# Attention on eight cores: the maxima unit of a step is issued behind the scores and the high product, in front of the low product

## The chip, the cores and the metric

One Trainium2 chip, eight cores. Every core runs the same program on its own half of one batch element (512 of 1024 rows; 4 elements, 2 cores each); the cores exchange nothing. The metric is the device time of the slowest core, in microseconds.

## The reference, cut to what matters

```python
x = x + xattn(layernorm(x), ctx, ctx, mask, ...)    # x 4x1024x512, ctx 4x1601x512
x = x + ffn(layernorm(x), w_gate, w_up, w_down)     # FP4 block quantisation, silu(gate)*up, down

def xattn(q_in, k_in, v_in, key_mask, ...):         # 16 heads of 64
    qw = (q_in @ Wq + bq).reshape(B, M, 16, 64)
    kw = (k_in @ Wk + bk).reshape(B, N, 16, 64)
    vw = (v_in @ Wv + bv).reshape(B, N, 16, 64)
    a = einsum('bmhd,bnhd->bhmn', qw, kw) / 8
    a = softmax(where(key_mask, a, -inf))
    return einsum('bhmn,bnhd->bmhd', a, vw).reshape(B, M, 1024) @ Wo + bo
```

## The kernel before

The program has four parts, one after the other: `project` (layer norm, projections of queries, keys and values, packing of the FP4 weights), `attend`, `project_out` and `ffn`. Values that a matmul takes are split in two parts, a rounded high part and the low rest, and the products of the parts are added. The change lies in `attend` alone.

`attend` goes through 16 heads of 13 tiles of 128 keys (KEYS is 1601, KT 13), 208 steps `e`, with all 512 queries of the core in the free dimension. The work of a tile:

- **Scores** (TensorE, lines 908 and 909): two matmuls of 128 by 512 into one of three banks `s_bank`. One row pair of the second carries the negative maximum of each query, so that the scores arrive with the maximum subtracted.
- **Exponent** (ScalarE, lines 991 and 993): the exponential twice, once rounded into `p_hi` (ring of 8), once in place in the bank.
- **Low part** (VectorE, line 1024, `low`): the bank minus `p_hi`, into `p_lo` (ring of 5). It frees the score bank (`lo_made`).
- **High product** (TensorE, line 919, `weigh_high`) of `p_hi` and the values, into `o_bank`, and **low product** (line 929, `weigh_low`) of `p_lo` and the values, into `l_bank`. The low product runs two steps behind, at the end of a head one; so the last step of a head (number 12) has two of them, and step 1 of a head has none.
- **Sums** (GpSimd, lines 845 and 849): the `p_hi` tiles of a head are added up for the softmax's denominator; line 834 adds the value bias to a finished head.

Beside this runs the work for other heads, which shares two banks, `c_bank` (`shared`, and the list `beside`):

- **Maxima units** of a later head: one product of queries and keys (128 queries by 512 keys, line 230), and on VectorE the maximum over its row (line 240). A head has 13 units: twelve such and a narrow last one for the 66 columns left of all four query tiles (four matmuls, line 233; maximum on line 242). Five units of head 1 are made in `project`; its other eight stand in steps 0 to 4. From head 2 on every step has one unit, until step 186. With steps numbered within a head from 0 to 12, a head's units lie in step 5 to step 4 of the next head: the narrow one in step 4. Behind it VectorE joins the maxima (line 245).
- **turn_max**, in step 6: the transpose of the joined maxima (line 949) and two small VectorE instructions (lines 1036, 1038) that make the rows which SP's `place_max` then copies to the queries by DMA.
- **out**, in step 5: the output product of the head before (lines 953 to 956, twelve pairs of weight load and matmul with small outputs), and on VectorE the reciprocal and the scaling (lines 1042 and 1044).

What sets the order is the program order of each engine. VectorE does in step `e`: `low(e)`, the output of step `e - 1` if there is one, then the units and the transpose of step `e`. TensorE does in step `e` what the loop at the end of its block says, which the change edits: first a unit (not where the step is number 6, `TURN_AT`), then `scores(e + 2)`, `weigh_high(e)`, the rest of `beside[e]`, and the low products of `low_at[e]`.

The waits that matter on TensorE: `scores(e + 2)` waits for `low(e - 1)` (three score banks); `shared(use)` waits until VectorE has freed the bank of `use - 2` (two banks, `c_freed`); `weigh_high(e)` waits for the first exponential of tile `e`, `weigh_low` for its low part. VectorE waits in `low(e)` for the second exponential, in a unit for its product (`c_filled`).

Of the kernel before, what the change touches and what calls it, by code (L numbers as in the profile page):

```python
# [29 lines left out]
KT = -(-KEYS // P)  # L30
# [691 lines left out]
def attend(nc, q_parts, k_parts, v_parts, bv, wo, o_all, wo_raw, front, ident):  # L722
# [11 lines left out]
    UNITS_END, TURN_AT, OUT_AT = 5, 6, 5  # L734
    ROW = DH + 2

    def pooled(h):
        return KT if h < HEADS - 1 else KT - 4

    def summed_by(h, t):  # L740

        return sum(pooled(i) for i in range(h)) + max(t + 1, 2)
# [16 lines left out]
    beside, use = {}, 0  # L759
# [9 lines left out]
    with ExitStack() as ctx:  # L769
# [40 lines left out]
        def key_b_query_c(h):  # L810

            return 32 * (h // HEAD_RING + 1) - (16 if h % HEAD_RING < 2 else 0)

        def key_a_queries(h):
            return 80 * (h // HEAD_RING + 1) - (48 if h % HEAD_RING < 2 else 0)
# [80 lines left out]
        @block.tensor  # L896
        def _(pe):
            def scores(e):
                h, t = divmod(e, KT)
                par, keys = h % HEAD_RING, slice(t * P, (t + 1) * P)  # L900
                tiles = heads[par]
                if t == 0:
                    pe.wait_ge(kq_loaded[par], key_a_queries(h))
                    pe.wait_ge(*front.placed(h))
                if e >= S_RING:
                    pe.wait_ge(lo_made, e - S_RING + 1)
                bank = s_bank[e % S_RING]
                nc.tensor.matmul(bank[:], tiles.key_a[:, keys], tiles.query_a[:], start=True, stop=False)  # L908
                nc.tensor.matmul(bank[:], tiles.key_b[:, keys], tiles.query_b[:], start=False, stop=True  # L909
                                 ).then_inc(scored, 1)  # L910

            def weigh_high(e):
                h, t = divmod(e, KT)
                if t == 0:
                    pe.wait_ge(v_loaded[h % HEAD_RING], 16 * (h // HEAD_RING + 1))
                    if h >= O_RING:
                        pe.wait_ge(o_copied, h - O_RING + 1)
                pe.wait_ge(hi_made, e + 1)
                nc.tensor.matmul(o_bank[h % O_RING][:], heads[h % HEAD_RING].val[:, t, 0:2 * DH],  # L919
                                 p_hi[e % HI_RING][:], start=(t == 0), stop=(t == KT - 1)).then_inc(hi_weighed, 1)  # L920

            def weigh_low(e):
                h, t = divmod(e, KT)
                if t == 0 and h >= 1:
                    pe.wait_ge(l_copied, h)
                pe.wait_ge(lo_made, e + 1)
                if t >= pooled(h):
                    nc.tensor.matmul(l_bank[0:ROW, :], sum_only[:], p_hi[e % HI_RING][:], start=False, stop=False)
                nc.tensor.matmul(l_bank[0:ROW, :], heads[h % HEAD_RING].val[:, t, DH:DH + ROW], p_lo[e % LO_RING][:],  # L929
                                 start=(t == 0), stop=(t == KT - 1)).then_inc(lo_weighed, 1)  # L930

            def shared(use, kind, h, what):
                bank, par = c_bank[use % C_RING], h % HEAD_RING
                if kind == "max" and what == UNITS[0]:
                    pe.wait_ge(kc_loaded[par], key_b_query_c(h))
                    if h < HEAD_RING:
                        pe.wait_ge(front.cleared, CLEARS * (h + 1))
                if kind == "turn_max":
                    pe.wait_ge(max_joined, h)
                if kind == "out":  # L940
                    pe.wait_ge(o_copied, h + 1)
                    pe.wait_ge(l_copied, h + 1)
                    pe.wait_ge(summed, summed_by(h, pooled(h) - 1))
                if use >= C_RING:
                    pe.wait_ge(c_freed, use - C_RING + 1)
                if kind == "max":
                    last = front.unit_product(bank, heads[par], what)
                elif kind == "turn_max":
                    last = nc.tensor.transpose(bank[0:XT, 0:P], front.nmax[:], ident[:])
                else:  # L950
                    for qt in range(XT):
                        rows, at = slice(qt * P, (qt + 1) * P), qt * ROW
                        nc.tensor.matmul(bank[:, at:at + ROW], o_raw[h % 2][:, rows], halves[:], start=True, stop=False)
                        nc.tensor.matmul(bank[:, at:at + ROW], o_low[h % 2][0:ROW, rows], ident[0:ROW, 0:ROW],
                                         start=False, stop=False)
                        last = nc.tensor.matmul(bank[:, at + DH:at + ROW], acc[h % 2][:, rows], ones[:],
                                                start=False, stop=True)
                last.then_inc(c_filled, 1)

            pe.wait_ge(front.queried, 7 * 16)  # L960
            for e in range(AHEAD):
                scores(e)
            for e in range(TILES):
                if e == 1:
                    pe.wait_ge(consts, 5)
                todo = list(beside[e])
                if todo and todo[0][1] == "max" and e % KT != TURN_AT:
                    shared(*todo.pop(0))
                if e + AHEAD < TILES:
                    scores(e + AHEAD)  # L970
                weigh_high(e)
                for item in todo:
                    shared(*item)
                for low in low_at[e]:
                    weigh_low(low)
            for low in low_at[TILES]:
                weigh_low(low)
            for item in last_work:
                shared(*item)
# [711 lines left out]
```

## Time and profile before

| | us |
|---|---|
| three timed runs | 690.61, 701.60, 705.92 (median 701.6) |
| profiled execution, its own time | 690.44 |
| its span on the slowest core (core 6) | 688.6 |
| spans of the eight cores | 682.0 to 688.6 |
| TensorE matmul busy, all of the span | 627.0 (91%) |
| VectorE busy | 550.5 (80%) |
| ScalarE busy | 346.9 (50%) |
| GpSimd busy | 470.9 (68%) |

`attend` lies between some 213 and 517 us of the span. In the rows, PE is TensorE's matmuls, PEld its weight loads, DVE is VectorE, ACT ScalarE and POOL GpSimd. A matmul is shown from the start of its slot to its modelled end, so consecutive matmuls overlap in the rows; consecutive VectorE instructions overlap a little too.

### The profile page before, as it was taken

What the parts mean: (1) busy time and instruction counts of PE and PEld (TensorE: products, weight loads), DVE (VectorE), ACT (ScalarE), POOL (GpSimd) and SP (SyncE); (2) the same over time, 40 slices, a digit from 0 to 9 for tenths busy, and PEclk for the clock granted to TensorE, in tenths of its full rate; (3) what the DMA queues carried; (4) which work ended last, traced back from release to release, by engine and by line L of the source; (5) the groups of instructions that cost most, each with busy time, mean ns of one, the idle gap of its engine ahead of it and who ended that gap; (6) DMA issues with size and microseconds to landing.
All of it is one profiled execution on the core that took longest, in us unless ns stands there. A gap on an engine that the chain in (4) does not pass through costs nothing. (4 is left out here: it accounts for less than half of the span.)

```text
span 688.6 us, 9738 instructions; the slowest of 8 cores (682.0 to 688.6 us)
## 1 busy us (share of the span) xinstructions
PE 627.0 (91%) x3136; PEld 521.0 (76%) x3136; DVE 550.5 (80%) x1007; ACT 346.9 (50%) x636; POOL 470.9 (68%) x409
## 2 busy tenths in 40 slices
PE   4989899879986999999999999999998975899997
PEld 4989788657764677777777777777766874799996
DVE  3299599998875988888888999888747989867675
ACT  4243222232314877777778787777865251222221
POOL 2028486486855998888888888888856564865752
PEclk9999999998998999999999999999998997999999
DMA  7978867678798956566676655663202000000001
GB/s 177 325 246 234 311 221 284 222 236 319 227 260 229 211 125 136 133 132 151 152 153 153 152 124 133 130 139 86 100 24 77 1 0 0 1 1 1 1 1 61
DMA packets 63461, 97.62 MB, mean 142 GB/s; under 512 B 6065, under 2 KB 43058, under 8 KB 63410
## 3 DMA queue, kind: packets, MB, share of 16 engines
q1 hardware_dynamic: 61122, 88.34, 47.7%
q0 software_dynamic: 2288, 8.66, 4.3%
q8 instruction: 25, 0.41, 0.3%
q14 instruction: 26, 0.21, 0.1%
HBM read 63.87 MB, written 32.00 MB: 139 GB/s over the span
## 5 line engine op out<-in xcount | busy, mean ns | idle before, releaser
L849 POOL TENSOR_TENSOR att_acc<-att_acc,att_p_hi 128x512 f32<-128x512 f32 x172 | 221.3, 1286 | 34.6 <-ACT att_p_hi L991 13.5
L991 ACT ACTIVATE att_p_hi<-att_s_bank 128x512 fp32r<-128x512 f32 x208 | 125.0, 601 | 63.5 <-PE att_s_bank L909 58.5
L1024 DVE TENSOR_TENSOR att_p_lo<-att_s_bank,att_p_hi 128x512 fp32r<-128x512 f32 x208 | 140.1, 674 | 12.7 <-ACT att_s_bank L993 11.8
L993 ACT ACTIVATE att_s_bank<-att_s_bank 128x512 f32<-128x512 f32 x208 | 125.2, 602 | 0.0
L240 DVE TENSOR_REDUCE front_pmax<-att_c_bank 128x1 f32<-128x512 f32 x175 | 117.7, 673 | 8.6 <-PE att_c_bank L230 8.5
L465 POOL TENSOR_TENSOR proj_a<-proj_a,proj_magic 128x1024 f32<-128x1024 f32 (+1 forms) x19 | 40.0, 2103 | 68.5 <-DVE proj_magic L657 68.4
L525 PE MATMUL proj_obank<-proj_w_hi,front_arena 128*128 128x512 f32 x208 | 68.3, 405 | 2.1 <-DVE front_stage L688 2.1
L525 PE MATMUL proj_obank<-front_arena,proj_w_hi 128*128 128x384 f32 (+2 forms) x224 | 60.9, 354 | 6.6 <-DVE front_stage L690 6.6
L908 PE MATMUL att_s_bank<-front_arena 128*128 128x512 f32 x143 | 59.0, 413 | 6.2 <-PEq L309 5.2
L909 PE MATMUL att_s_bank<-front_arena 128*128 128x512 f32 x143 | 57.1, 399 | 0.0
L919 PE MATMUL att_o_bank<-att_p_hi,front_arena 128*128 128x512 f32 x143 | 56.7, 396 | 0.0
L929 PE MATMUL att_l_bank<-att_p_lo,front_arena 128*66 128x512 f32 x143 | 55.9, 403 | 0.0
L230 PE MATMUL att_c_bank<-front_arena 128*128 128x512 f32 x115 | 47.1, 411 | 4.3 <-DVE front_pmax L240 4.3
L525 PEld LDWEIGHTS proj_obank<-proj_w_hi,front_arena 128*128 128x128 f32 x208 | 40.1, 193 | 12.2 <-DVE front_stage L688 2.6
L525 PEld LDWEIGHTS proj_obank<-front_arena,proj_w_hi 128*128 128x128 f32 x224 | 42.7, 197 | 7.8 <-DVE front_arena L611 3.6
L588 ACT ACTIVATE front_stage<-proj_obank,proj_bk 128x384 fp32r<-128x384 f32 (+2 forms) x32 | 18.8, 593 | 46.6 <-DMA dram_k_parts<-front_stage 42.8
L525 PE MATMUL proj_obank<-proj_w_lo,front_arena 128*128 128x512 f32 x104 | 41.8, 402 | 0.0
L586 ACT ACTIVATE front_stage<-proj_obank 128x512 fp32r<-128x512 f32 x26 | 15.1, 598 | 49.2 <-DMA dram_v_parts<-front_stage 28.2
L525 PE MATMUL proj_obank<-front_arena,proj_w_lo 128*128 128x384 f32 (+2 forms) x112 | 39.5, 352 | 0.0
L908 PEld LDWEIGHTS att_s_bank<-front_arena 128*128 128x128 f32 x143 | 27.5, 192 | 15.8 <-issue 6.9
L1477 POOL TENSOR_TENSOR kept_hidden<-kept_hidden,ffn_magic 128x384 f32<-128x384 f32 (+1 forms) x16 | 15.0, 941 | 34.7 <-DVE ffn_magic L1609 34.7
L230 PEld LDWEIGHTS att_c_bank<-front_arena 128*128 128x128 f32 x115 | 22.0, 192 | 17.2 <-DVE front_pmax L240 8.0
(234 smaller groups left out, 1603.2 us busy)
## 6 DMA issues: line engine op xcount, KB each, us to landing
dram_v_parts<-front_stage SPq DMA_DIRECT2D x26, 512.0 KB, 3.5
front_arena<-dram_k_parts SPq DMA_DIRECT2D x33, 400.5 KB, 6.6
front_arena<-dram_v_parts SPq DMA_DIRECT2D x11, 832.0 KB, 9.6
dram_k_parts<-front_stage SPq DMA_DIRECT2D x16, 384.0 KB, 3.9
proj_a<-in_w_gate_up POOLq DMA_DIRECT2D x11, 512.0 KB, 7.0
front_arena<-dram_q_parts SPq DMA_DIRECT2D x36, 128.0 KB, 7.4
att_val<-dram_v_parts SPq DMA_DIRECT2D x5, 832.0 KB, 9.4
dram_q_parts<-front_stage SPq DMA_DIRECT2D x8, 512.0 KB, 9.6
```

The source lines that it names most:

```text
L230: return nc.tensor.matmul(bank[:], tiles.query_c[:, qt * P:(qt + 1) * P], tiles.key_b[:, c * self.WIDE:(c + 1) * self.WIDE], start=True, s ...
L240: return self.nc.vector.tensor_reduce(self.pmax[h % 2][:, qt, c:c + 1], bank[:], AX.X, ALU.max)
L465: nc.gpsimd.tensor_tensor(slot, slot, mag, ALU.add).then_inc(snapped, 1)
L525: last = nc.tensor.matmul(bank[:, 0:n], lhs, rhs, start=(k == 0 and s == v == 0), stop=(k == DK - 1 and s == 1))
L849: nc.gpsimd.tensor_tensor(acc[h % 2][:], acc[h % 2][:], p_hi[e % HI_RING][:].bitcast(F32), ALU.add).then_inc(summed, 1)
L908: nc.tensor.matmul(bank[:], tiles.key_a[:, keys], tiles.query_a[:], start=True, stop=False)
L909: nc.tensor.matmul(bank[:], tiles.key_b[:, keys], tiles.query_b[:], start=False, stop=True).then_inc(scored, 1)
L919: nc.tensor.matmul(o_bank[h % O_RING][:], heads[h % HEAD_RING].val[:, t, 0:2 * DH], p_hi[e % HI_RING][:], start=(t == 0), stop=(t == KT - ...
L929: nc.tensor.matmul(l_bank[0:ROW, :], heads[h % HEAD_RING].val[:, t, DH:DH + ROW], p_lo[e % LO_RING][:], start=(t == 0), stop=(t == KT - 1) ...
L991: nc.scalar.activation(p_hi[e % HI_RING][:], s_bank[e % S_RING][:], ACT.Exp, scale=DH ** -0.5).then_inc(hi_made, 1)
L993: nc.scalar.activation(s_bank[e % S_RING][:], s_bank[e % S_RING][:], ACT.Exp, scale=DH ** -0.5).then_inc(exped, 1)
L1024: nc.vector.tensor_tensor(p_lo[e % LO_RING][:], s_bank[e % S_RING][:], p_hi[e % HI_RING][:].bitcast(F32), ALU.subtract).then_inc(lo_made, 1)
```

## The change

TensorE no longer takes a unit in front of the scores. Everything that stands in `beside[e]` is issued behind the high product, the unit first, and in front of the low products. The other engines' programs stay as they are.

```diff
             for e in range(TILES):
                 if e == 1:
                     pe.wait_ge(consts, 5)
-                todo = list(beside[e])
-                if todo and todo[0][1] == "max" and e % KT != TURN_AT:
-                    shared(*todo.pop(0))
                 if e + AHEAD < TILES:
                     scores(e + AHEAD)
                 weigh_high(e)
-                for item in todo:
+                for item in beside[e]:
                     shared(*item)
                 for low in low_at[e]:
                     weigh_low(low)
```

## Rows read from the trace of the kernel before

**Rows 1.** The page, its head: the span.

```profile
span 688.6 us, 9738 instructions; the slowest of 8 cores (682.0 to 688.6 us)
```

**Rows 2.** Busy time by stretch, 245 to 489 us, with its columns.

```profile
core 6: us, PE busy (x) PEld busy (x) DVE busy (x) ACT busy (x) POOL busy (x), PEclk, DMA share, GB/s
...
245.00:489.00 244.00, 238.27 (x1210) 186.86 (x1211) 215.74 (x403) 190.44 (x364) 210.88 (x171) 1.00 0.59 130
```

**Rows 3.** Waits, 250 to 480 us: total us, times, longest.

```profile
DVE att_inv L1042 <- PE att_c_bank L956: 17.4, 12, 1.5
...
PEld att_c_bank L230 <- DVE front_pmax L240: 9.7, 12, 0.8
DVE front_pmax L240 <- PE att_c_bank L230: 6.9, 12, 0.6
...
PEld att_s_bank L908 <- DVE att_p_lo L1024: 2.0, 11, 0.2
```

**Rows 4.** Timeline of VectorE: start, us, line, instruction [idle before].

```profile
263.93 0.18 DVE L1042 RECIPROCAL att_inv<-att_c_bank 128x4 f32<-128x4 f32 x1 [1.47 <-PE att_c_bank L956]
...
387.37 0.68 DVE L1024 TENSOR_TENSOR att_p_lo<-att_s_bank,att_p_hi 128x512 fp32r<-128x512 f32 x1
...
391.55 0.42 DVE L242 TENSOR_REDUCE front_pmax<-att_c_bank 128x4 f32<-128x264 f32 x1
...
...
393.29 0.68 DVE L1024 TENSOR_TENSOR att_p_lo<-att_s_bank,att_p_hi 128x512 fp32r<-128x512 f32 x1
395.38 0.18 DVE L1042 RECIPROCAL att_inv<-att_c_bank 128x4 f32<-128x4 f32 x1 [1.42 <-PE att_c_bank L956]
...
396.60 0.69 DVE L240 TENSOR_REDUCE front_pmax<-att_c_bank 128x1 f32<-128x512 f32 x1 [0.57 <-PE att_c_bank L230]
...
397.72 0.67 DVE L1024 TENSOR_TENSOR att_p_lo<-att_s_bank,att_p_hi 128x512 fp32r<-128x512 f32 x1
...
399.51 0.67 DVE L240 TENSOR_REDUCE front_pmax<-att_c_bank 128x1 f32<-128x512 f32 x1
...
403.70 0.67 DVE L1024 TENSOR_TENSOR att_p_lo<-att_s_bank,att_p_hi 128x512 fp32r<-128x512 f32 x1
```

**Rows 5.** Timeline of TensorE's matmuls.

```profile
388.90 0.40 PE L929 MATMUL att_l_bank<-att_p_lo,front_arena 128*66 128x512 f32 x1
...
390.33 0.53 PE L233 MATMUL att_c_bank<-front_arena 128*128 128x66 f32 x4
...
391.24 0.40 PE L919 MATMUL att_o_bank<-att_p_hi,front_arena 128*128 128x512 f32 x1
...
392.62 0.33 PE L953 MATMUL att_c_bank<-att_halves,att_o_raw 128*128 128x66 f32 x2
...
396.18 0.39 PE L230 MATMUL att_c_bank<-att_key_b,att_query_c 128*128 128x512 f32 x1
...
397.35 0.50 PE L230 MATMUL att_c_bank<-att_key_b,att_query_c 128*128 128x512 f32 x1 [0.44 <-DVE front_pmax L240]
...
399.76 0.39 PE L230 MATMUL att_c_bank<-att_key_b,att_query_c 128*128 128x512 f32 x1
...
400.91 0.39 PE L230 MATMUL att_c_bank<-att_key_b,att_query_c 128*128 128x512 f32 x1
```

**Rows 6.** Timeline of TensorE's weight loads.

```profile
388.09 0.19 PEld L908 LDWEIGHTS att_s_bank<-front_arena 128*128 128x128 f32 x1 [0.25 <-DVE att_p_lo L1024]
...
397.34 0.19 PEld L230 LDWEIGHTS att_c_bank<-att_key_b,att_query_c 128*128 128x128 f32 x1 [0.81 <-DVE front_pmax L240]
```

**Rows 7.** Busy time by stretch, columns as in rows 2, three stretches.

```profile
210.00:215.00 5.00, 1.18 (x3) 1.02 (x4) 0.17 (x1) 1.28 (x1) 1.11 (x9) 0.71 1.03 332
215.00:220.00 5.00, 4.69 (x14) 3.22 (x12) 3.25 (x6) 3.94 (x8) 4.81 (x7) 0.60 0.35 80
...
235.00:240.00 5.00, 5.00 (x23) 3.83 (x22) 4.91 (x9) 4.63 (x11) 4.57 (x5) 1.00 1.04 225
```

## The prediction, made before the changed kernel was run

> **What bounds the kernel now.** First the page: the span is 688.6 us on the slowest core [rows 1]. The times show 690.44 us for this profiled execution, so 1.8 us lie around the span. The sum below starts from 690.4. The three timed runs (690.6, 701.6 and 705.9) have their lowest beside it and a median 11 us higher; I forecast for a run like the profiled one.
>
> Next the stretches. From 245 to 489 us attention runs with maxima units in every step, and there TensorE is busy 238 of 244 us at a granted clock of 1.00 [rows 2]. That looks like a kernel bound by TensorE, but busy overlaps: a 512-column matmul is shown with 0.39 us and the next begins 0.23 us after it. From one maxima unit to the next TensorE takes 1.15 us (399.76 to 400.91, five matmuls) [rows 5]. VectorE has two instructions per step, the low part and the maximum; from 397.72 to 403.70 it starts ten of them, 0.598 us each, so 1.20 us a step [rows 4]. VectorE is the slower one, and in the timeline it has no idle time from 396.60 until the same place of the next head but for two waits. One is the reciprocal, which waits 1.42 us for the output product of the head before (until 395.38). The other is the maximum at 396.60, which waits 0.57 us. They repeat in every head: the waits view has them 12 times each between 250 and 480 us, 17.4 and 6.9 us [rows 3]. So a head lasts VectorE's work plus these two waits: from the reciprocal at 263.93 to that at 395.38 are seven heads of 18.78 us [rows 4].
>
> I number the 13 steps of a head 0 to 12. The output product is issued in step 5, the maxima's transpose in step 6, the narrow last unit (four 66-column matmuls, L233) in step 4.
>
> **The change part by part.** It adds and removes no instruction. It issues 173 of the 190 maxima units later: those of the steps numbered 6 (14 of them) and the second ones of three early steps stand there already. A unit is one weight load and one matmul (the narrow one four of each); none issues a DMA, and no wait of SP or GpSimd is moved. TensorE's cycle was unit, two score matmuls, high product, low product. Now it is scores, high product, unit, low product. The scores of tile e+2 wait for the low part of tile e-1, because three score banks rotate; behind that wait now stands the unit of step e as well.
>
> *What it gives.* Once per head, in step 7, the unit's weight load waits 0.81 us for the bank that VectorE frees late [rows 6]; the scores behind it will no longer wait. I cost the gain at nothing. VectorE reaches its low part at 397.72 with its inputs long there, and works without a gap from there [rows 4]. Scores that come earlier only lie longer in their bank. The bounds of this item are 0 and the whole 0.81.
>
> *What it costs.* Take a step in which the scores wait for a low part. Today's example: the low part starts at 387.37, the weight load that waits for it at 388.09 [rows 4, 6]; after two score matmuls and the high product the slot of the low product comes at 388.90 [rows 5]. That is 1.53 us after the low part's start. With the change, the unit stands in just this slot. VectorE takes a unit's result 0.42 us after its slot when it waits for it (396.18 to 396.60) [rows 4, 5]. So the unit is ready 1.95 us after that low part began, while VectorE, three instructions on, wants it after 3 x 0.60 = 1.80. VectorE is 0.15 us late. The delay doesn't come in every step: the low part of the next tile ran ahead of the delay, so the next unit is just in time. It is a loop over two steps, low part, scores, high product, unit, maximum, next low part: 1.95 + 0.60 = 2.55 us instead of 2.40.
>
> One head, from the low part of step 7 at 397.72, which nothing in the change moves:
> - Step 8: 397.72 + 1.95 = 399.67 instead of 399.51 [rows 4]: 0.16 late. TensorE would be ready for these scores at 397.9, so it does wait. Step 9: on time.
> - Steps 10 and 12: 0.15 each.
> - Step 12 has two low products. To the next unit TensorE has six slots, 6 x 0.23 = 1.38 instead of VectorE's 1.20: 0.18 late in step 0 of the next head.
> - Step 1 (no low product) on time. Step 2: 0.15. Step 3 on time.
> - Step 4, the narrow unit: its four matmuls last 0.53 [rows 5], its result is there 0.56 after its slot, not 0.42: 0.15 + 0.14 = 0.29 late.
> - Steps 5 and 6: call X the start of the narrow maximum (391.55 today). Its slot is X - 0.56, and TensorE spends 0.45 on it (390.33 to the high product at 391.24, less two slots). Low product X - 0.11, scores X + 0.12, high product X + 0.58, unit X + 0.81, output product X + 1.04. From the output product's first matmul to the reciprocal are 2.76 us (392.62 to 395.38): X + 3.80, today X + 3.83 [rows 4, 5]. The long wait shrinks by 0.03 relative to X and swallows the small delay of the unit of step 5 (after the low part of step 6, at 393.29 today, VectorE has 1.42 us of it).
>
> Sum of a head: 0.16 + 0.15 + 0.15 + 0.18 + 0.15 + 0.29 - 0.03 = 1.05 us, period 19.83. Units stand in every step from step 5 of head 0 to step 4 of head 14: 14 such stretches, 14 x 1.05 = 14.7 us. The first five steps and the 21 after the last unit I put at nothing. **690.4 + 14.7 = 705.1 us.**
>
> Bounds of the 0.15: the result is taken at the earliest when the matmul's 0.39 us are over [rows 5], 0.03 sooner in six places (0.87 a head, 12 us, 702.6). At the latest, with the 0.50 that the unit after a wait lasts at 397.35 [rows 5], 0.08 later in six places (1.53 a head, 21 us, 711.8). I take 0.42, the row in which VectorE really waited for such a unit. The 0.18 and the 0.14 stand on counted slots alone; if neither comes, the low end is 0.32 x 14 = 4.5 us lower, 698. GpSimd doesn't become the bound: it is busy 211 of 244 us [rows 2], and heads grow longer. No loaded tile becomes due sooner.
>
> *The clock.* It stays 1.00 through 245 to 489 us although TensorE stands for 0.81 us once per head [rows 2, 6]; it was 0.60 in 215 to 220 us, after five us with 1.18 us of work, and 1.00 from 235 to 240 [rows 7]. The Trainium skill ("TensorE: Matmul & The Clock Gate", "A second HAM failure mode: psum-queue depth-cycling") says that frequent tiny idle moments between groups of matmuls, as a rotation of PSUM banks makes them, can send the clock back and forth between its two levels. The change makes just such moments more frequent. The rows so far speak for a clock that stays, so this is a rival and no term of the sum.
>
> **The rivals.**
> - *No change, 690.4 us.* VectorE stays the pace and the unit reaches it in time. This decides itself at 1.80 us: if the slot comes 0.15 us sooner after the low part than today's 1.53, nothing is late. For it: in most steps the scores don't wait today (11 times, 2.0 us between 250 and 480 [rows 3]). Against it: that is because the unit ahead of them fills the time; without it TensorE arrives nearly 0.5 us too early.
> - *Not slower but faster, 679.1 us.* TensorE is the real pace, and the 0.81 us that it stands in each head come back ([rows 3] have 12 of them, 9.7 us): 14 x 0.81 = 11.3. It needs VectorE's waits for the output product to shrink as much. For it: TensorE's product is what both long waits of VectorE end on. Against it: the scores of step 9 that it would bring forward go to VectorE work that has no gap.
> - *The clock falls, 734 us.* In 215 to 220 us, at 0.60, 14 matmuls were made; in 235 to 240, at 1.00, it was 23 [rows 7]. Nine slots of 0.23 are 2.1 us per fall; one fall per head, 14 x 2.1 = 29, beside the 14.7. Against it: rows 2 and 6.
>
> **How the numbers follow.** The loop over two steps: 0.79, with its own range of 698 to 712. No change: 0.13. Faster by TensorE's stall: 0.05. The clock: 0.03. A measurement of this kernel tells about 2% from no change, which is 13.8 us, to 704.2. The forecast lies hardly above that, and its share beyond is put at two thirds: 0.53, with the clock 0.56 for slower by over 2%. Within 2%: 0.26 of the forecast's share, 0.13 and 0.03 of the others, 0.42. Faster by over 2% would need more than all of TensorE's stalls in step 7: 0.02. The range runs from no change, 689, to a little over the upper bound, 714; it leaves out the clock, the faster case and a part of the forecast's edge.
>
> **What would show it.** Right: reciprocals of successive heads 19.8 us apart instead of 18.78; maxima units wait for TensorE some six times per head, not once, most of them 0.15 us; the scores' weight loads wait for low parts about every step; the 0.81 us wait of the unit's weight load in step 7 gone; the reciprocal's wait still near 1.4; clock 1.00. Wrong: the period unchanged with VectorE still gapless (the slot came in time), the period shorter by 0.8 (TensorE was the pace), or maxima late in every step and not every second (the loop is another one).

## The result and the profile after

The changed kernel takes 705.78 us (median of four runs, 705.32 to 706.69), the kernel before 690.46 at the lowest. The ratio is 1.0234, with a 95% interval of 1.0213 to 1.0254: 16 us slower. The forecast was 705.1. In some executions of several kernels here the cores of a die show a lower granted clock and take some per cent longer, so the median of the four of before is 696.1 and the ratios, which leave most of these out, are what is compared.

The page's head; the slowest core is now core 4:

```profile
span 704.9 us, 9738 instructions; the slowest of 8 cores (696.2 to 704.9 us)
```

The stage, 245 to 505 us, as in [rows 2]:

```profile
core 4: us, PE busy (x) PEld busy (x) DVE busy (x) ACT busy (x) POOL busy (x), PEclk, DMA share, GB/s
...
245.00:505.00 260.00, 252.62 (x1224) 180.44 (x1222) 225.95 (x405) 193.48 (x366) 211.56 (x172) 1.00 0.56 124
```

TensorE is still shown as busy nearly all the time, and its clock is 1.00. Neither says where 16 us went. The waits do (250 to 500 us, 12 to 13 heads; total us, times, longest; [rows 3] have 250 to 480 us, some 12 heads):

```profile
PEld att_s_bank L908 <- DVE att_p_lo L1021: 44.9, 103, 1.1
...
DVE att_inv L1039 <- PE att_c_bank L956: 15.4, 12, 1.3
...
DVE front_pmax L240 <- PE att_c_bank L230: 6.9, 12, 0.6
...
DVE front_pmax L242 <- PE att_c_bank L233: 2.6, 12, 0.2
PEld att_c_bank L230 <- DVE front_pmax L240: 2.2, 12, 0.2
```

The scores' weight loads wait 103 times for a low part, 45 us in all, where they waited 11 times and 2 us [rows 3]. The unit's weight load waited 9.7 us and now waits 2.2. New is the wait of the narrow maximum (L242), 0.2 us in every head. The waits of the other maxima (L240) are still the 12 of 0.57 us: the small delays, under 0.2 us, are not listed as waits. They are seen in the starts of VectorE's timeline:

```profile
267.69 0.18 DVE L1039 RECIPROCAL att_inv<-att_c_bank 128x4 f32<-128x4 f32 x1 [1.28 <-PE att_c_bank L956]
...
389.51 0.69 DVE L1021 TENSOR_TENSOR att_p_lo<-att_s_bank,att_p_hi 128x512 fp32r<-128x512 f32 x1 [0.15 <-issue]
390.12 0.68 DVE L240 TENSOR_REDUCE front_pmax<-att_c_bank 128x1 f32<-128x512 f32 x1
390.71 0.68 DVE L1021 TENSOR_TENSOR att_p_lo<-att_s_bank,att_p_hi 128x512 fp32r<-128x512 f32 x1
391.50 0.69 DVE L240 TENSOR_REDUCE front_pmax<-att_c_bank 128x1 f32<-128x512 f32 x1
392.10 0.68 DVE L1021 TENSOR_TENSOR att_p_lo<-att_s_bank,att_p_hi 128x512 fp32r<-128x512 f32 x1
392.70 0.68 DVE L240 TENSOR_REDUCE front_pmax<-att_c_bank 128x1 f32<-128x512 f32 x1
393.30 0.68 DVE L1021 TENSOR_TENSOR att_p_lo<-att_s_bank,att_p_hi 128x512 fp32r<-128x512 f32 x1
394.08 0.69 DVE L240 TENSOR_REDUCE front_pmax<-att_c_bank 128x1 f32<-128x512 f32 x1
...
402.44 0.68 DVE L1021 TENSOR_TENSOR att_p_lo<-att_s_bank,att_p_hi 128x512 fp32r<-128x512 f32 x1
403.34 0.43 DVE L242 TENSOR_REDUCE front_pmax<-att_c_bank 128x4 f32<-128x264 f32 x1 [0.22 <-PE att_c_bank L233]
...
405.14 0.68 DVE L1021 TENSOR_TENSOR att_p_lo<-att_s_bank,att_p_hi 128x512 fp32r<-128x512 f32 x1
407.11 0.18 DVE L1039 RECIPROCAL att_inv<-att_c_bank 128x4 f32<-128x4 f32 x1 [1.28 <-PE att_c_bank L956]
```

From 267.69 to 407.11 are seven heads, 19.92 us each, where [rows 4] have 18.78. The low part of step 7 starts at 389.51, its unit 0.61 later, the next low part 0.59 later, and then the unit of step 8 only 0.79 later (391.50). After that follow three starts 0.60 apart. The next late one is the unit of step 10 (394.08). From one late unit to the next are 2.58 us: that is the time round the loop, forecast with 2.55, where VectorE's work of two steps is 2.40. The narrow maximum starts 0.90 after its low part (402.44 to 403.34). Starts that follow no late unit are 0.60 apart as before, so VectorE's own pace isn't where the time went.

The weight loads of step 7's unit and of step 8's scores, and the matmul of step 8's unit:

```profile
388.91 0.19 PEld L230 LDWEIGHTS att_c_bank<-front_arena 128*128 128x128 f32 x1 [0.18 <-DVE front_pmax L240]
...
390.25 0.19 PEld L908 LDWEIGHTS att_s_bank<-att_query_a,att_key_a 128*128 128x128 f32 x1 [1.09 <-DVE att_p_lo L1021]
```

```profile
391.06 0.40 PE L230 MATMUL att_c_bank<-front_arena 128*128 128x512 f32 x1
```

The unit of step 7 waits 0.18 us, not 0.81 [rows 6]; the scores behind the low product now wait 1.09. Their low part began at 389.51, the weight load came through at 390.25, the unit's slot at 391.06, and VectorE took the result at 391.50. That is 1.55 and 0.44 us, 1.99 in all, against the forecast's 1.53 and 0.42. In the other heads from 250 to 500 us the unit of step 8 starts 0.74 to 0.77 after its low part, 0.14 to 0.17 late; in the head shown it is 0.79.

### The profile page after: what moved, and what is told of

Read it like the earlier page. It is cut to its first block and busy times, and to the rows that moved or that the text cites. A ratio compares the mean times of both kernels' runs of the same rounds, so it can differ in the third digit from the quotient of the medians.

```text
span 704.9 us, 9738 instructions; the slowest of 8 cores (696.2 to 704.9 us)
## 1 busy us (share of the span) xinstructions
PE 643.1 (91%) x3136; PEld 513.2 (73%) x3136; DVE 558.9 (79%) x1007; ACT 349.5 (50%) x636; POOL 470.0 (67%) x409
## 5 line engine op out<-in xcount | busy, mean ns | idle before, releaser
L240 DVE TENSOR_REDUCE front_pmax<-att_c_bank 128x1 f32<-128x512 f32 x175 | 120.2, 688 | 14.1 <-PE att_c_bank L230 8.5
L908 PE MATMUL att_s_bank<-front_arena 128*128 128x512 f32 x143 | 64.8, 453 | 9.6 <-DVE att_p_lo L1021 6.4
L909 PE MATMUL att_s_bank<-front_arena 128*128 128x512 f32 x143 | 57.4, 401 | 0.0
L919 PEld LDWEIGHTS att_o_bank<-att_p_hi,front_arena 128*128 128x128 f32 x143 | 27.1, 190 | 6.6 <-ACT att_p_hi L988 0.3
```

The lines of the kernel that those rows point to most:

```text
L240: return self.nc.vector.tensor_reduce(self.pmax[h % 2][:, qt, c:c + 1], bank[:], AX.X, ALU.max)
```

## The experiments

The theory: low part, scores (three banks), high product, unit, maximum and next low part close a loop over two steps. It is longer than VectorE's work of two steps by the amount by which the unit's result comes after 1.80 us. The rivals: TensorE's stop in front of the scores is the loss, wherever the unit stands; the output product's place; every moved unit has its own price.

### The unit one slot sooner, and one slot later

One slot sooner, as an edit of the changed kernel:

```diff
+                todo = list(beside[e])
                 if e + AHEAD < TILES:
                     scores(e + AHEAD)
+                if todo and todo[0][1] == "max" and e % KT != TURN_AT:
+                    shared(*todo.pop(0))
                 weigh_high(e)
-                for item in beside[e]:
+                for item in todo:
                     shared(*item)
```

> The unit is issued one slot (0.23 us) sooner than in the changed kernel: scores, unit, high product, low products. Theory (a loop over two steps: low part, scores, unit, maximum, next low part; VectorE is late only if the unit's result comes more than 1.80 us after the low part's start): now 1.72 us, in time in plain steps. What is left is the step after the two low products (about 0.18) and the narrow unit (about 0.06 to 0.2): 0.2 to 0.4 us a head, 3 to 5 us over the kernel before, 693 to 696. Rival A (TensorE loses time whenever its scores wait for the low part with no unit in front of them, wherever the unit then stands): as slow as the changed kernel, 706. Rival B (the reason is the output product, now issued behind the unit in step 5): also 706, since step 5 keeps that order.

Measured: 695.86 us, ratio 1.010 (1.0056 to 1.0145), 4 to 10 us; the theory's range was 693 to 696.

```profile
PEld att_s_bank L908 <- DVE att_p_lo L1024: 27.2, 84, 0.9
...
DVE front_pmax L240 <- PE att_c_bank L230: 6.9, 12, 0.6
```

(Waits, 250 to 480 us.) TensorE's scores wait 84 times, 27 us, a good part of what they wait in the changed kernel; and yet the loss is 4 to 10 us and not 16. A stop in front of the scores isn't in itself the loss.

The other way, again as an edit of the changed kernel, behind the low products (in steps 5 and 6 as in the changed kernel):

```diff
+                if e % KT in (OUT_AT, TURN_AT):
+                    for item in beside[e]:
+                        shared(*item)
                 for low in low_at[e]:
                     weigh_low(low)
+                if e % KT not in (OUT_AT, TURN_AT):
+                    for item in beside[e]:
+                        shared(*item)
```

> The unit is issued one slot later than in the changed kernel, behind the low products (steps 5 and 6 as in the changed kernel). Theory: the result comes 2.18 us after the low part's start, 0.38 too late instead of 0.15, in six places of a head 0.23 more, 1 to 1.4 us a head on top of the change, 718 to 724. Rival A (lost is only that the unit no longer fills TensorE's time ahead of the scores): the same 706 as the changed kernel. Rival B (output product in step 5): 706, as that step is not touched.

Measured: 721.94 us, ratio 1.0484 (1.0414 to 1.0554), in the theory's range.

```profile
DVE front_pmax L240 <- PE att_c_bank L230: 18.8, 44, 0.6
...
DVE att_inv L1043 <- PE att_c_bank L956: 12.7, 11, 1.2
```

(Waits, 250 to 480 us.) Now the delays are long enough to be listed: 44 waits of maxima for a unit, not 12. Three places in the same order of work, a slot of 0.23 us apart, give 696, 706 and 722 us. The rivals' 706 for both is out, and with it the output product in step 5, whose place was the same in all three.

### Every second unit, every fourth unit

In this section and the next the edits are edits of the kernel before:

```diff
-                if todo and todo[0][1] == "max" and e % KT != TURN_AT:
+                if todo and todo[0][1] == "max" and e % 2 == 1 and e % KT != TURN_AT:
```

> Only the units of even steps are issued late, those of odd steps ahead of the scores as before. Theory: one late unit in two closes the loop just as well, since the delay of 0.15 us comes only every second step anyhow; most of the loss stays, 12 to 14 of 16 us, about 703. Rival C (each unit that is moved costs its own share): half of the loss, 8 us, 698.

Measured: 705.29 us, ratio 1.0223 (1.0194 to 1.0253), some 15 us.

```profile
PEld att_s_bank L908 <- DVE att_p_lo L1024: 27.3, 67, 0.7
...
DVE front_pmax L240 <- PE att_c_bank L230: 7.4, 18, 0.6
```

```profile
348.67 0.69 DVE L240 TENSOR_REDUCE front_pmax<-att_c_bank 128x1 f32<-128x512 f32 x1 [0.16 <-PE att_c_bank L230]
...
351.25 0.69 DVE L240 TENSOR_REDUCE front_pmax<-att_c_bank 128x1 f32<-128x512 f32 x1
...
353.83 0.69 DVE L240 TENSOR_REDUCE front_pmax<-att_c_bank 128x1 f32<-128x512 f32 x1
```

(Waits, 250 to 480 us, and the late units of one head in VectorE's timeline.) With half of the units back in front of the scores the loss is nearly the whole one, a little over the expected 12 to 14 us. A price per unit, 8 us, is out: it is a loop over two steps, and one late unit in two closes it. The late units follow each other every 2.58 us, as in the changed kernel.

With `e % 4 != 0` in the same line only every fourth unit is late:

> Only the units of every fourth step are issued late, the others as in the kernel before. Theory (loop over two steps; a late unit costs 0.15 us wherever TensorE's scores wait for the low part, and a late unit in the next step costs nothing more): 46 late units in the stretch, those beside the output product, the step number 6 and TensorE's busy places cost nothing, about 0.35 to 0.55 us a head, 5 to 8 us, 695.5 to 698.5. Rival C (each moved unit its share): a quarter of 16 us, 4 us, 694.5. The two lie near each other here; the every-second kernel tells more, this one adds how the loss grows from none over a fourth and a half to all.

Measured: ratio 1.015 (1.0099 to 1.0202), 7 to 14 us, the profiled execution 696.9 us. The ratio lies mostly above the expected range. The four shortest of the ten executions lie in it: they took 696.4 to 697.0 us, 6 to 7 us above the 690 of the kernel before. So does the length of a head, 19.26 us (reciprocals at 264.15 and 341.20, four heads), 0.48 more than before. This is nearer to the theory than to a fourth of 16 us (694.5), but the two lie too near each other for more.

### Step 7 alone

```diff
-                if todo and todo[0][1] == "max" and e % KT != TURN_AT:
+                if todo and todo[0][1] == "max" and e % KT not in (TURN_AT, TURN_AT + 1):
```

> The kernel before, with the unit of step 7 alone issued late: the one place where the unit waited 0.81 us in front of the scores. Theory (VectorE has no gap there, so the scores come earlier for nothing): that wait goes and the time stays, 690.5 within 1 us, period of a head 18.78. Rival (TensorE is the pace, its stall comes back): 14 x 0.81 = 11 us less, 679.

Measured: 691.11 us, ratio 1.0013 (0.9998 to 1.0027).

```profile
DVE att_inv L1042 <- PE att_c_bank L956: 17.1, 12, 1.4
PEld att_s_bank L908 <- DVE att_p_lo L1024: 15.9, 62, 0.7
...
PEld att_c_bank L230 <- DVE front_pmax L240: 2.2, 12, 0.2
```

(Waits, 250 to 480 us.) The unit's 9.7 us of waiting [rows 3] are down to 2.2, the scores' waits are up from 2.0 to 15.9, and the reciprocal waits as before. TensorE's waiting moves to the scores, and the time stays. The gain was worth nothing, as forecast.

### VectorE's maximum one step later

TensorE as in the changed kernel; VectorE takes the items of step e - 1 behind the low part of step e:

```diff
-                for item in ([i for i in beside[e - 1] if i[1] == "out"] if e else []):
+                for item in (beside[e - 1] if e else []):
                     shared(*item)
-                for item in beside[e]:
-                    if item[1] != "out":
-                        shared(*item)
-                if t == UNITS_END - 1 and h + 1 < HEADS:
+                if t == UNITS_END and h + 1 < HEADS:
                     join_max(h + 1)
```

> The changed kernel on TensorE; VectorE takes the unit of a step one step later, behind the next low part, and joins the maxima one step later. TensorE's order and its waits for the low part stay. Theory: the loop is cut, since the next low part no longer stands behind the late unit (1.95 us after the low part's start against 3.0 us, five instructions on); VectorE is the pace again, period of a head 18.5 to 18.8, 687 to 691. Rival A (what costs is TensorE standing in front of the scores): 706, as in the changed kernel.

Measured: the profiled execution 696.86 us, the others up to 705.05, no ratio. The expected 687 to 691 us were missed; the length of a head held where the clock stayed up. VectorE's reciprocals there:

```profile
381.49 0.18 DVE L1039 RECIPROCAL att_inv<-att_c_bank 128x4 f32<-128x4 f32 x1 [1.59 <-PE att_c_bank L956]
...
400.01 0.18 DVE L1039 RECIPROCAL att_inv<-att_c_bank 128x4 f32<-128x4 f32 x1 [1.59 <-PE att_c_bank L956]
...
418.51 0.18 DVE L1039 RECIPROCAL att_inv<-att_c_bank 128x4 f32<-128x4 f32 x1 [1.59 <-PE att_c_bank L956]
```

These are 18.52 and 18.50 us apart: the loop is cut. But the windows (columns as in [rows 2]; the first row is the stage, the others lie around one fall of the clock) show something else:

```profile
245.00:485.00 240.00, 236.51 (x1141) 185.90 (x1139) 208.05 (x384) 181.14 (x346) 199.32 (x162) 0.94 0.60 132
...
357.00:361.00 4.00, 3.68 (x28) 3.15 (x27) 2.80 (x6) 2.18 (x5) 3.57 (x4) 1.00 1.14 262
361.00:365.00 4.00, 4.00 (x15) 3.03 (x15) 2.90 (x7) 1.32 (x3) 2.23 (x3) 0.59 0.03 7
365.00:369.00 4.00, 4.00 (x19) 3.05 (x18) 3.58 (x7) 3.57 (x8) 3.33 (x4) 0.98 0.01 1
```

The granted clock is 0.94 over the stage, since it falls to its lower level (1.2 GHz) some times, and a head with a fall takes longer (20.06 us between the reciprocals at 262.62 and 282.68); from 361 to 365 us it is 0.59, with 15 matmuls in place of 19. What TensorE did before:

```profile
357.87 0.39 PE L230 MATMUL att_c_bank<-front_arena 128*128 128x512 f32 x1
358.58 0.41 PE L953 MATMUL att_c_bank<-att_halves,att_o_raw 128*128 128x66 f32 x2 [0.32 <-DVE front_pmax L242]
...
361.51 0.44 PE L908 MATMUL att_s_bank<-front_arena 128*128 128x512 f32 x1
361.75 0.63 PE L909 MATMUL att_s_bank<-front_arena 128*128 128x512 f32 x1
362.18 0.63 PE L919 MATMUL att_o_bank<-att_p_hi,front_arena 128*128 128x512 f32 x1
```

```profile
PE att_c_bank L953 <- DVE front_pmax L242: 3.5, 12, 0.3
```

(The last line is from the waits, 250 to 480 us.) The unit of step 5 is followed by a stop of 0.32 us, one of 12 in as many heads, then by the output product's small matmuls from 358.58 on. Right behind these, from 361.75, the slots of 512-column matmuls are 0.43 us long, not 0.23. The stop comes from the narrow maximum, which VectorE now takes only behind the low part of step 5, and whose bank the output product wants. So it was taken on time again, and all else left (an edit of the kernel just shown):

```diff
+            due = [[] for _ in range(TILES + 1)]
+            for e in range(TILES):
+                for item in beside[e]:
+                    due[e if e % KT == UNITS_END - 1 else e + 1].append(item)
...
-                for item in (beside[e - 1] if e else []):
+                for item in sorted(due[e], key=lambda i: i[0]):
                     shared(*item)
-                if t == UNITS_END and h + 1 < HEADS:
+                if t == UNITS_END - 1 and h + 1 < HEADS:
```

> As the kernel with the maximum one step later, but VectorE takes the narrow unit of step 4 in step 4, so that its bank is free before the output product of step 5 wants it. In the kernel with the maximum later the heads at full clock were 18.5 us apart, but the granted clock fell to half some times in the stage, and TensorE stood 0.28 us right in front of the output product. Theory (the loop was cut; what that kernel lost was the clock, and it fell because that stop made the stretch of small matmuls longer): the stop goes, clock 1.00 in the stage, period 18.3 to 18.6, 682 to 688 us. Rival (the clock falls for another reason that comes with the later maxima, such as the longer row of work without a pause): it falls as often as there, 695 to 700 us.

Measured: 681.20 us, ratio 0.986 (0.9826 to 0.9893).

```profile
245.00:485.00 240.00, 240.00 (x1251) 193.22 (x1250) 221.25 (x413) 194.48 (x373) 214.21 (x175) 1.00 0.59 132
```

```profile
DVE att_inv L1039 <- PE att_c_bank L956: 12.9, 12, 1.1
...
PEld att_c_bank L230 <- DVE front_pmax L240: 2.4, 13, 0.2
```

(The stage's window, and waits from 250 to 480 us.) The clock is 1.00 over the stage, the reciprocal's wait is down to 1.1 us, and the list has neither a row of scores that wait for a low part nor the maximum's 6.9 us [rows 3]. The time is a little under the expected 682 to 688, and the heads are 17.98 us apart (reciprocals at 265.96 and 337.89, four heads), under the expected 18.3 to 18.6. So TensorE's order of the changed kernel, which lost 16 us with VectorE's old order, is some 9 us (7 to 12) faster than the kernel before with a VectorE order that suits it. More went than the loop: VectorE now takes the low part of step 7 ahead of the unit of step 6, for whose product it used to wait. TensorE's old order with this order of VectorE was not run.

### Two versions of the kernel before that take away VectorE's waits

First `e % KT != TURN_AT` is struck out, so that the unit of step 6 too comes in front of the scores:

> The kernel before, but the unit of step 6 too is issued in front of the scores, right behind the output product and its low product. Theory (VectorE is the pace, and its waits are what a head costs above its work): its 0.57 us wait for this unit goes, as the unit comes three slots, 0.69 us, sooner: 0.4 to 0.57 us a head, 6 to 8 us less than before, 683 to 685. Rival (the wait goes over to the next thing behind the output product, the transpose or the scores): 690.

Measured: 683.75 us, in the expected range, ratio 0.9876 (0.9777 to 0.9975), a wide interval of 2 to 15 us.

```profile
DVE att_inv L1042 <- PE att_c_bank L956: 17.1, 12, 1.4
...
PEld att_s_bank L908 <- DVE att_p_lo L1024: 6.5, 29, 0.3
```

(Waits, 250 to 480 us.) The maximum's 6.9 us [rows 3] are gone from the list and the reciprocal's wait stays: the rival, that the wait goes over to the next thing, is out. Then VectorE also takes the low part of step 7 ahead of the output:

```diff
...
+                held = e % KT == TURN_AT and e >= KT
+                for item in beside[e]:
+                    due[e + 2 if item[1] == "out" else e + 1 if held else e].append(item)
...
+                for item in sorted(due[e], key=lambda i: i[0]):
                     shared(*item)
...
```

> As the kernel with the unit of step 6 early, and VectorE takes the low part of step 7 in front of the output (and unit and transpose of step 6 behind it): the low part's 0.60 us then lie inside the wait of 1.42 us for the output product. Theory: the wait shrinks by 0.6, but TensorE, which then has less slack, gives back about half of it in the later steps: 0.2 to 0.6 us a head less than with the early unit alone, 8 to 14 us less than before, 677 to 682. Rival (TensorE, with five matmuls a step and the output product, 17.6 to 18 us a head, becomes the bound): no gain over the early unit, 684.

Measured: from 679.79 to 722.50 us, no verdict. The same kernel once more:

> The same kernel as the one with the low part of step 7 in front of the output, with more rounds, since its times lay far apart: in its profile the heads were 18.0 us apart or less and the execution took 679.8 us. Theory (VectorE's waits are what a head costs above its work): the profiled time stands, 678 to 682, 1.3 to 1.7% faster than before. Rival (its median of 698 is its real time, since TensorE without a pause is slowed): 690 to 700.

Measured: 679.28 us, ratio 0.985 (0.9823 to 0.9877).

```profile
DVE att_inv L1042 <- PE att_c_bank L956: 10.6, 13, 0.8
...
DVE att_p_lo L1024 <- ACT att_s_bank L993: 3.0, 15, 0.3
```

(Waits, 250 to 480 us.) The reciprocal waits 10.6 us in 13 heads, not 17.4 in 12; a small wait of the low part for its exponential appears. This and the version with VectorE's maximum later are the fastest here, and their intervals overlap.

## Why the prediction was right

- **What bounds the kernel** (VectorE, with two waits per head): held. TensorE's wait of 0.81 us per head, taken from its place, gave nothing (ratio 1.0013), and a wait of VectorE taken away, 0.57 us per head, gave some 7 us.
- **The gain at nothing**: held, by the same kernel.
- **The loop, 0.15 us late per two steps**: held (places one slot apart, every second unit, the maximum later). Round it are 2.58 us in place of the forecast 2.55.
- **The walk through a head**: six late places were forecast with 1.08 us. The shown head has them at 0.19, 0.18, 0.12, 0.18, 0.16 and 0.30 (the narrow unit, forecast with 0.29). Two steps that were to be on time, 11 and 5, are 0.04 late. So this stretch was a little too small: from the low part of step 7 to the narrow maximum are 13.83 us (389.51 to 403.34), where the kernel before has 12.57 (378.98 to 391.55):

```profile
378.98 0.69 DVE L1024 TENSOR_TENSOR att_p_lo<-att_s_bank,att_p_hi 128x512 fp32r<-128x512 f32 x1 [0.15 <-issue]
```

- **The long wait of VectorE**: from the narrow maximum to the reciprocal are 3.77 us (403.34 to 407.11), 3.80 forecast and 3.83 before. The wait itself is 1.28, 0.14 less than in the row of before. It also swallows small delays, as forecast: the low part of step 6 starts 1.80 behind the narrow maximum (405.14), 1.74 before. That it would stay near 1.4, as the list of signs has it, missed.
- **Sum**: over seven heads 19.92 us per head were measured, 19.83 forecast, so 1.14 in place of 1.05; times 14 that is 16.0, and the ratio gives 16. The sum is nearer than its terms: the late places came out larger than forecast and the long wait shorter, and the two partly cancel. VectorE's instructions are shown a little longer too (the page's mean of the maximum is 688 ns, it was 673; why, no run tells), but where no unit is late they start 0.60 us apart as before.
- **The clock** stayed at 1.00 in the changed kernel, as forecast, although the scores' weight loads wait 103 times. The Trainium skill ("TensorE: Matmul & The Clock Gate", "A second HAM failure mode: psum-queue depth-cycling") reports a kernel in which frequent tiny stops between groups of matmuls sent the clock back and forth; for this change the trace doesn't agree, with 1.00 from 245 to 505 us. In the kernel with the maximum later, with one stop per head in front of the small matmuls, it fell, and with the narrow maximum on time, without that stop, it did not. The pair shows that the narrow maximum's place in VectorE's order decided it. That it did so through the stop, and through the stop's place in front of the small matmuls, is argued: the kernel before stands longer once per head (0.81 us for the weight load of step 7's unit [rows 6]) at 1.00, but no run moved that stop alone.

## What to carry to other kernels

Where two engines work through the same items in order and hand banks to and fro, count the time round each loop of waits, over as many steps as it spans, and set it beside the slowest engine's work for as many steps: here 0.15 to 0.18 us over 2.40 decided 16 us, and a slot of 0.23 us either way was 696, 706 or 722. Moving an instruction on one engine is half a change: the same order of TensorE was 16 us slower or some 9 us faster than before, by where VectorE took the results. Taking away waits of an engine that isn't the pace brings nothing; first take those of the one that is.

## What the runs showed of the hardware

Not expected: in one head a stop of 0.32 us right ahead of the output product's small matmuls was followed by a granted clock at the lower level (slots of 0.43 us in place of 0.23, 15 matmuls in place of 19 in four us), and other heads with such a stop kept 18.5 us; but 103 waits of weight loads between large matmuls left the clock at 1.00.
